# Layer three's rows of a graph stack: the neighbours' bias as one more matmul, the leaky steps as two Prelu on ScalarE

## The chip, the core and the metric

The kernel runs on one core of one Trainium2 chip (trn2), as one launch. The metric is the device time of that launch in microseconds; the time of the kernel before is the median of three runs.

## What is computed

Four graph layers run one after the other on 2048 nodes with 256 features. Each takes a layernorm and a relu of the residual x and adds its result to x. The change lies in the third, which the reference calls `_L2_gnn_ref`:

```
keep = Ab & (jnp.cumsum(Ab.astype(jnp.int32), axis=1) <= neibor_num)      # at most 64 neighbours
cnt = keep.sum(axis=1, keepdims=True).astype(X.dtype)
nb_sum = keep.astype(X.dtype) @ X
nb_mean = nb_sum / jnp.maximum(cnt, 1.0)
xj = jax.nn.leaky_relu(nb_mean @ W_nb.T + b_nb)
xi = jax.nn.leaky_relu(X @ W_line.T + b_line)
return xi + jnp.where(cnt > 0, xj, jnp.zeros((), X.dtype))
```

The slope of the leaky step is 0.01. The second layer is a mean over neighbours with two linear maps and a relu; the fourth is a gated recurrence of five steps.

## The kernel before

Every engine has its own program, written out by hand in order; engines wait for one another by counting semaphores, so the order on an engine is the order of the text. Nothing is planned or reordered by a scheduler. The residual X stays in SBUF as 16 tiles of 128 rows by 256 columns in f32. Matmul operands are f16 in two halves, a high one (a rounded copy, by ScalarE) and a low one (the remainder, by VectorE); a product of two such operands takes three matmuls for each of the two halves of the 256 inputs, six in all (`rows_tensor`, L540), and a bias is one more matmul of a matrix of ones with `brow`, whose row 0 and row 32 hold the bias' two halves (L544).

Layers two and three (`L` = 1 and 2) share their code. For each layer:

- **Sums** (`first_sums`, L495): the sums over neighbours, 256 matmuls of 512 columns, in eight PSUM banks. Four banks go first, in quarters of four tiles (32 matmuls each), so that they can begin when four tiles of the normalized rows are there. A quarter waits for its tiles' high and low halves (`h_hi`, `h_lo`). ScalarE and VectorE read the sums into QT (L526, L532). At the end TensorE also waits for SP's transposes (`turn_in`).
- **A fold** of weights for the last layer (L673, L680).
- **Rows**: 16 tiles. TensorE multiplies the tile of the normalized rows by the own weights into the left half of a bank, and that of the sums by the neighbours' weights into the right half (L540, L544); three banks take turns, and from tile 3 on it waits until tile t - 3 has been read, by both `d_sf` and `d_v`. In the same loops ScalarE and VectorE turn the results into the new X and begin the next layernorm: `norm_vector` (statistics L426, aggregate L421, a reciprocal and a product for every four tiles, L432 and L434, low half L441) and `norm_scalar` (a square root for every four tiles L450, Relu with scale and bias columns L457, high half L462), some steps behind the rows: the high half of tile t - 8 and the low half of tile t - 9 stand in step t. As soon as the low halves of four tiles are there, the next layer's sums can begin.

In layer two (`L` = 1) the rows take one ScalarE copy (L946) and two VectorE operations a tile: `value` (L1312) adds the copy to the neighbours' part times 1/degree, `join` (L1319) takes the relu and adds X. In layer three (`L` = 2) a tile takes: on ScalarE a copy with 0.01 (L941, into SF01) and a Relu with 0.99 (L943, into SF), both from the left half; on GpSimd their sum (L401) and its addition to X (L404); on VectorE `value` (L1312: the right half times 1/count, plus the neighbours' bias, which is broadcast to all rows in `bn_bc`), the leaky step (L1323) and `join` (L1327: times "has neighbours", plus X). The copies wait until GpSimd is done with the tile of two steps back (`d_u`), `join` waits for GpSimd's tile.

SP's queue holds all loads and the transposes in order (`turn`, L308): a transposing DMA for each tile as soon as its halves are there, then the write of X to DRAM (L330), the last bias row (L333) and the read back (L335). ScalarE's first work for the last layer (L965) waits for that bias row.

Of the kernel before, what the change touches and what calls it, by code (L numbers as in the profile page):

```python
# [6 lines left out]
def gnn_stack_kernel(nc, x_in, adj_t, w, out):  # L7
# [42 lines left out]
    with ctx:  # L50
# [82 lines left out]
        SF01 = at(DQ_O + 3 * K * D * 4, 2 * D, F32).rearrange("p (b d) -> p b d", b=2)  # L133
# [26 lines left out]
        bn_bc = b_row  # L160
# [59 lines left out]
        d_u = [sem(f"d_u{n}") for n in range(3)]  # L220
        b2_hi, b2_lo, d_xi, d_lr, up_a, up_b = sem("b2_hi"), sem("b2_lo"), sem("d_xi"), sem("d_lr"), sem("up_a"), sem("up_b")
# [4 lines left out]
        d_own = sem("d_own")  # L226
# [35 lines left out]
        def _(sp):  # L262
# [69 lines left out]
            sp.wait_ge(d_v[2], T)  # L332
            sp.dma_start(b_row[0:1, 0:D], w["l3_o2b"].rearrange("(a n) -> a n", a=1)).then_inc(row_in, 16)  # L333
# [19 lines left out]
        def _(pool):  # L353
# [183 lines left out]
        def rows_tensor(dst, src, wt, t, width, bias):  # L537
# [5 lines left out]
            if bias:  # L543
                mm = nc.tensor.matmul(dst, ones[:, :], brow[:, 0:width], start=False, stop=True)  # L544
# [4 lines left out]
        def _(pe):  # L549
# [15 lines left out]
            def feature_tensor(t):  # L565
# [8 lines left out]
                rows_tensor(PS[:, 6 + t % 2, 0:DC], HT0, W0, t, DC, True).then_inc(feat, 1)  # L574
# [111 lines left out]
            for L in (1, 2):  # L686
# [4 lines left out]
                else:  # L691
                    pe.wait_ge(b2_hi, 1)
                    pe.wait_ge(b2_lo, 1)
                pe.wait_ge(q_lo[L], 7)
# [9 lines left out]
                for t in range(T):  # L704
                    pe.wait_ge(q_lo[L], K * NC)
                    if t >= 3:
                        pe.wait_ge(d_v[L], t - 2)
                        pe.wait_ge(d_sf[L], t - 2)
                    rows_tensor(PS[:, BANK[t % 3], 0:D], HT, W1S if L == 1 else W2S, t, D, True)
                    rows_tensor(PS[:, BANK[t % 3], D:2 * D], QT, W1Q if L == 1 else W2Q, t, D, False)\  # L710
                        .then_inc(d_mm[L], 1)
# [96 lines left out]
            for t in range(T):  # L808
# [3 lines left out]
                rows_tensor(PS[:, t % 2, 0:D], QT, WO2, t, D, True).then_inc(o2_mm, 1)  # L812
# [3 lines left out]
        def _(act):  # L816
# [100 lines left out]
            for L in (1, 2):  # L917
                if L == 1:
                    for i in range(LN_BEGUN, LN_STEPS):
                        norm_scalar(1, HN, HT, i)  # L920

# [41 lines left out]
            act.wait_ge(row_in, 16 * 4)  # L963
# [85 lines left out]
        def _(dve):  # L1049
# [225 lines left out]
            for L in (1, 2):  # L1275
                if L == 1:
# [17 lines left out]
                    sync(degb_cp, 2)  # L1294

# [4 lines left out]
                else:  # L1300
                    state_low(6, 2, WO2)
                    sync(row_in, 16 * 3)
# [3 lines left out]
                def value(t):  # L1306

                    sync(d_mm[L], t + 1)
                    sync(d_sf[L], t + 1)
                    if t >= 2:  # L1310
                        sync(d_x[L], t - 1)
                    v.scalar_tensor_tensor(SV2[:, t % 2, :], PS[:, BANK[t % 3], D:2 * D], deg[:, 3 + L, t:t + 1],  # L1312
                                           SF[:, t % 2, :] if L == 1 else bn_bc[:, :], ALU.mult, ALU.add)\
                        .then_inc(d_v[L], 1)

                def join(t):
# [158 lines left out]
```

## Time and profile before

| | us |
|---|---|
| median of 3 runs | 1116.69 |
| lowest and highest run | 1115.75, 1121.87 |
| the profiled execution | 1118.71 |
| its span, first to last instruction | 1116.9 |
| TensorE busy in matmuls | 1037.9 (93%) |
| VectorE busy | 657.1 (59%) |
| ScalarE busy | 471.4 (42%) |
| GpSimd busy | 57.9 (5%) |

The profile's page gives busy time by engine, slices of the span, the DMA queues, the chain of work that ended last and the costliest groups of instructions. Times within the trace are microseconds from the span's start. PE is TensorE, PEld its weight load, DVE VectorE, ACT ScalarE, POOL GpSimd, SP the engine whose queue issues most DMAs; L12 is line 12 of the kernel before. Consecutive operations of an engine overlap a little, so a loop's pace is read from starts, not from durations. On the chain of waits TensorE holds 76% of the span.

### The profile page before, as it was taken

The numbers are of one execution on the slowest core, as the hardware profiler recorded it, in microseconds if no ns is written. First come the engines' busy times: TensorE is split into PE (matmuls) and PEld (weight loads), VectorE is DVE, ScalarE is ACT, GpSimd is POOL, SyncE is SP. The second block draws the span as 40 slices with busy tenths as digits, with TensorE's granted clock in tenths as the row PEclk, the third lists the DMA queues.
The fourth block names the chain that finished last, engine by engine and source line by source line (L and its number), as shares of the span: only waits on it lengthen the run. The fifth ranks groups of instructions, "written<-read, shape, count | busy, mean of one in ns | idle before, by whom it ended". The sixth has DMA issues, their size and how long they took to land.

```text
span 1116.9 us, 17499 instructions
## 1 busy us (share of the span) xinstructions
PE 1037.9 (93%) x7333; PEld 600.6 (54%) x7333; DVE 657.1 (59%) x1151; ACT 471.4 (42%) x644; POOL 57.9 (5%) x83
## 2 busy tenths in 40 slices
PE   3879988989699999979999999999999999999988
PEld 2528988889534854644444444444444444444435
DVE  5598999999951361492278216841585147702784
ACT  5558688999561161253134013411332123302333
POOL 4022110000000000350000000000000000000000
PEclk9999999999989999999999999999999999999999
DMA  8910101101250040017001100110012001200002
GB/s 151 131 42 2 40 39 54 63 39 42 62 125 1 29 74 8 1 34 193 1 10 29 39 1 1 38 38 1 1 32 45 1 1 20 43 15 1 1 0 77
DMA packets 80920, 42.51 MB, mean 38 GB/s; under 512 B 63941, under 2 KB 77769, under 8 KB 79817
## 3 DMA queue, kind: packets, MB, share of 16 engines
q1 hardware_dynamic: 77768, 37.19, 12.8%
q0 software_dynamic: 2304, 4.20, 3.8%
q8 instruction: 58, 0.95, 0.3%
q14 instruction: 22, 0.17, 0.1%
q10 hardware_dynamic: 768, 0.00, 0.0%
HBM read 35.01 MB, written 4.26 MB: 35 GB/s over the span
## 4 chain that ended last, share of the span: by engine, by line
PE 76%; DVE 10%; issue 2%; ACT 1%; DVEq 0%
PE ps L495 34%; PE ps L726 14%; PE ps L722 14%; PE ps L540 5%; PE ps L638 3%; DVE arena L1200 3%; PE ps L624 3%; DVE arena L1186 2%; DVE arena L1129 2%; PE ps L673 1%; PE ps L803 1%; DVE arena L1170 1%; DVE arena L1176 0%; PE ps L544 0%; PE ps L680 0%
## 5 line engine op out<-in xcount | busy, mean ns | idle before, releaser
L495 PE MATMUL ps<-arena 128*128 128x512 fp8e4 x1792 | 390.9, 380 | 13.6 <-DVE arena L441 13.6
L495 PEld LDWEIGHTS ps<-arena 128*128 128x128 f16 x1792 | 175.7, 98 | 226.9 <-ACT arena L462 14.3
L532 DVE SCALAR_TENSOR_TENSOR arena<-ps,arena 128x512 f16<-128x512 f32 x56 | 38.5, 691 | 263.3 <-ACT arena L526 263.2
L882 ACT ACTIVATE arena<-arena 128x2048 fp8e4<-128x2048 f32 x96 | 183.4, 1988 | 3.0 <-PE ps L638 3.0
L722 PE MATMUL ps<-arena 128*128 128x512 f16 x720 | 175.0, 379 | 0.0
L726 PE MATMUL ps<-arena 128*128 128x512 f16 x720 | 175.0, 379 | 0.0
L526 ACT ACTIVATE arena<-ps 128x512 f16<-128x512 f32 x56 | 33.0, 595 | 268.8 <-PE ps L495 268.8
L638 PE MATMUL ps<-arena 128*128 128x132 f16 x2048 | 127.9, 222 | 18.4 <-DVE arena L1129 11.6
L638 PEld LDWEIGHTS ps<-arena 128*128 128x128 fp8e4 x2048 | 120.3, 98 | 22.7 <-DVE arena L1200 8.9
L1367 DVE SCALAR_TENSOR_TENSOR ps<-degb,vcol,ps 128x512 f32<-128x512 f16 x120 | 89.0, 752 | 60.5 <-PE ps L726 60.3
L726 PEld LDWEIGHTS ps<-arena 128*128 128x128 f16 x720 | 70.5, 98 | 84.9
L722 PEld LDWEIGHTS ps<-arena 128*128 128x128 f16 x720 | 70.4, 98 | 85.0 <-issue 0.2
L982 ACT ACTIVATE arena<-ps,b_col 128x512 f32<-128x512 f32 x80 | 54.7, 687 | 112.5 <-DVE ps L1367 112.1
L540 PE MATMUL ps<-arena 128*128 128x256 f16 (+1 forms) x576 | 76.3, 280 | 11.7 <-issue 7.5
L1200 DVE TENSOR_TENSOR arena<-arena 128x512 int32<-128x512 int32 x128 | 85.3, 689 | 0.0
L540 PEld LDWEIGHTS ps<-arena 128*128 128x128 f16 x576 | 55.5, 100 | 25.0 <-issue 13.5
L624 PE MATMUL ps<-arena 128*128 128x132 f16 x1024 | 66.9, 223 | 0.0
L624 PEld LDWEIGHTS ps<-arena 128*128 128x128 fp8e4 x1024 | 62.8, 98 | 0.0
L997 ACT ACTIVATE arena<-ps,b_col 128x512 f32<-128x512 f32 x40 | 27.5, 687 | 56.8 <-DVE ps L1367 56.8
L1004 ACT ACTIVATE arena<-arena 128x512 f16<-128x512 f32 x40 | 24.6, 630 | 51.3 <-DVE arena L1401 51.3
L457 ACT ACTIVATE arena<-arena,nmr,rstd 128x256 f32<-128x256 f32 x64 | 37.9, 592 | 15.6 <-DVE arena L441 9.6
L1186 DVE TENSOR_SCALAR arena<-arena 128x2048 fp8e4<-128x2048 f32 x32 | 43.3, 1354 | 0.0
(136 smaller groups left out, 787.1 us busy)
## 6 DMA issues: line engine op xcount, KB each, us to landing
arena<-source_scores SPq DMA_DIRECT2D x8, 1024.0 KB, 4.7
arena<-in_adj_t POOLq DMA_DIRECT2D x16, 256.0 KB, 20.4
arena<-in_x SPq DMA_DIRECT2D x2, 1024.0 KB, 7.5
residual<-arena SPq DMA_DIRECT2D x1, 2048.0 KB, 7.7
arena<-residual SPq DMA_DIRECT2D x1, 2048.0 KB, 8.2
out<-arena SPq DMA_DIRECT2D x8, 256.0 KB, 2.1
arena<-arena SPq DMA_TRANSPOSE x112, 2.5
arena<-in_l_r_t SPq DMA_DIRECT2D x3, 256.0 KB, 2.8
```

Source lines behind the costliest of these rows:

```text
L495: mm = nc.tensor.matmul(PS[:, n, :], HN[:, t, s, k * P:(k + 1) * P], adj[:, t, c * CH:(c + 1) * CH], start=(t == 0 and s == 0), stop=(t == ...
L532: nc.vector.scalar_tensor_tensor(QT[:, 1, k, c * CH:(c + 1) * CH], PS[:, n, :], 1.0 / ST, QT[:, 0, k, c * CH:(c + 1) * CH], ALU.mult, ALU. ...
L540: mm = nc.tensor.matmul(dst, src[:, a, k, t * P:(t + 1) * P], wt[:, b, k, 0:width], start=(k == 0 and a == b == 0), stop=(not bias and k = ...
L624: mm = t_.matmul(dst, AT[:, t, i * P:(i + 1) * P], FT[:, 2 * g:2 * g + 2, t, :, 1, :], start=(t == 0), stop=(t == T - 1))
L638: mm = t_.matmul(acc(i), MS[:, (h * T + t) % NM, i * P:(i + 1) * P], FT[:, h, t].rearrange("p s e c -> p s (e c)"), start=(t == 0 and i % ...
L722: t_.matmul(PS[:, bank, :], WQG[gate][:, a, k, o], QT[:, b, k, c * CH:(c + 1) * CH], start=(k == 0 and a == b == 0), stop=False)
L726: mm = t_.matmul(PS[:, bank, :], WSG[gate][:, a, k, o], state[:, b, k, cols], start=False, stop=(k == K - 1 and a == 1))
L882: a_.activation(MS[:, n % NM, :], SBC[h % 2], ACT.Relu, scale=BIG, bias=BIGS[:, h, t:t + 1], saturate=False).then_inc(y_act, 1)
L982: a_.activation(dst, PS[:, gate * K + k2, :], ACT.Sigmoid, scale=1.0 / PR, bias=b_col[:, (4 + gate) * K + k2:(4 + gate) * K + k2 + 1])\
L1186: v.tensor_scalar(MS[:, n % NM, :], SBC[h % 2], NEGS[:, h, t:t + 1], None, ALU.is_gt, saturate=False)\
L1200: v.tensor_tensor(MS_BITS[:, n % NM, :], MS_BITS[:, n % NM, :], AT_BITS[:, t, :], ALU.bitwise_and)\
L1367: v.scalar_tensor_tensor(PS[:, bank, :], degb[:, c * CH:(c + 1) * CH], vcol[:, bank:bank + 1], PS[:, bank, :], ALU.mult, ALU.add)\
```

## The change

The neighbours' bias leaves VectorE. TensorE adds it by one more matmul for each tile (the second call of `rows_tensor` now has a bias too): the stationary operand is KEPT, for each node the smaller of its degree and 64 in every partition, the moving one NROW, whose rows 0 and 32 hold the two halves of the bias. So the right half of the bank holds sum plus count times bias; divided by the count it is mean plus bias, and a node without neighbours gets 0. ScalarE takes both leaky steps from PSUM with Prelu: the left half with a constant scale into SF (`d_sf`), the right half with the column 1/count as scale into SV2 (`d_v`). VectorE adds SF to X (`value`) and SV2 to X (`join`). GpSimd has no work in the rows; TensorE's wait for a bank is now for ScalarE alone, and ScalarE's wait for a free buffer is for `join` of two tiles back (`d_x`) instead of GpSimd.

Once, ahead of layer two's sums being read, the operands are prepared: SP loads the bias row ahead of layer two's transposes, GpSimd clears NROW, ScalarE writes its high half, VectorE the minimum of `degb` and 64 over 2048 columns and NROW's low half. The bias' broadcast load in SP's queue goes; the load of the last bias row takes its two waits.

```diff
-            sp.wait_ge(b2_hi, 1)
-            sp.wait_ge(b2_lo, 1)
-            sp.dma_start(bn_bc[:, :], w["l2_bn"].rearrange("(a n) -> a n", a=1).to_broadcast([P, D]))\
-                .then_inc(row_in, 16)
...
+            sp.dma_start(NROW_F[0:1, :], w["l2_bn"].rearrange("(a n) -> a n", a=1)).then_inc(bn_in, 16)
...
-            for t in range(T):
-                pool.wait_ge(d_xi, t + 1)
-                pool.wait_ge(d_sf[2], t + 1)
-                g.tensor_tensor(SF[:, t % 2, :], SF[:, t % 2, :], SF01[:, t % 2, :], ALU.add)\
-                    .then_inc(d_own, 1)
-                pool.wait_ge(d_own, t + 1)
-                g.tensor_tensor(X[:, t, :], X[:, t, :], SF[:, t % 2, :], ALU.add).then_inc(d_u[2], 1)
+            pool.wait_ge(m_used, H * T)
+            g.memset(NROW[:, :], 0.0).then_inc(bn_zero, 1)
...
-                    rows_tensor(PS[:, BANK[t % 3], D:2 * D], QT, W1Q if L == 1 else W2Q, t, D, False)\
-                        .then_inc(d_mm[L], 1)
+                    rows_tensor(PS[:, BANK[t % 3], D:2 * D], QT, W1Q if L == 1 else W2Q, t, D,
+                                None if L == 1 else (KEPT[:, t * P:(t + 1) * P], NROW)).then_inc(d_mm[L], 1)
...
+                    act.wait_ge(bn_in, 16)
+                    act.wait_ge(bn_zero, 1)
+                    a_.activation(NROW[0:1, :], NROW_F[0:1, :], ACT.Copy, scale=PR).then_inc(bn_hi, 1)
...
-                            act.wait_ge(d_v[1] if L == 1 else d_u[2], t - 1)
+                            act.wait_ge(d_v[1] if L == 1 else d_x[2], t - 1)
                         if L == 2:
-                            a_.activation(SF01[:, t % 2, :], PS[:, BANK[t % 3], 0:D], ACT.Copy, scale=0.01 / PR)\
-                                .then_inc(d_xi, 1)
-                            a_.activation(SF[:, t % 2, :], PS[:, BANK[t % 3], 0:D], ACT.Relu, scale=0.99 / PR)\
-                                .then_inc(d_sf[2], 1)
+                            a_.activation(SF[:, t % 2, :], PS[:, BANK[t % 3], 0:D], ACT.Prelu, scale=1.0 / PR,
+                                          alpha=0.01).then_inc(d_sf[2], 1)
+                            a_.activation(SV2[:, t % 2, :], PS[:, BANK[t % 3], D:2 * D], ACT.Prelu,
+                                          scale=deg[:, 5, t:t + 1], alpha=0.01).then_inc(d_v[2], 1)
...
+                    v.tensor_scalar(KEPT, degb[:, :], CAP, None, ALU.min).then_inc(kept_row, 1)
+                    sync(bn_hi, 1)
+                    split_low(NROW[32:33, :], NROW_F[0:1, :], PR, NROW[0:1, :]).then_inc(bn_lo, 1)
...
+                    else:
+                        sync(d_sf[2], t + 1)
+                        v.tensor_tensor(X[:, t, :], X[:, t, :], SF[:, t % 2, :], ALU.add).then_inc(d_xi, 1)
...
-                        v.scalar_tensor_tensor(SV2[:, t % 2, :], SV2[:, t % 2, :], 0.01, SV2[:, t % 2, :],
-                                               ALU.mult, ALU.max).then_inc(d_lr, 1)
-                        sync(d_lr, t + 1)
-                        sync(d_u[2], t + 1)
-                        v.scalar_tensor_tensor(X[:, t, :], SV2[:, t % 2, :], deg[:, 2, t:t + 1], X[:, t, :],
-                                               ALU.mult, ALU.add).then_inc(d_x[2], 1)
+                        sync(d_xi, t + 1)
+                        v.tensor_tensor(X[:, t, :], X[:, t, :], SV2[:, t % 2, :], ALU.add).then_inc(d_x[2], 1)
```

On VectorE, a late step of layer three's rows stood so before (a step begins with `value`; the operations on `ps` read PSUM):

```order
L1312 SCALAR_TENSOR_TENSOR arena<-ps,deg,b_row 128x256
L1323 SCALAR_TENSOR_TENSOR arena<-arena 128x256
L1327 SCALAR_TENSOR_TENSOR arena<-arena,deg 128x256
L421 BN_AGGR mv<-stats 128x2
L426 BN_STATS stats<-arena 128x6
L441 TENSOR_TENSOR arena<-arena 128x256
```

and in the changed kernel (its line numbers; L1319 is `value`, L1328 `join`, L414, L419 and L434 the layernorm's):

```order
L1319 TENSOR_TENSOR arena<-arena 128x256
L1328 TENSOR_TENSOR arena<-arena 128x256
L414 BN_AGGR mv<-stats 128x2
L419 BN_STATS stats<-arena 128x6
L434 TENSOR_TENSOR arena<-arena 128x256
```

Three row operations became two, none of which reads PSUM; the layernorm's part of the step is the same.

On ScalarE, a stretch of late steps in layer three's rows of the changed kernel (L941 and L943 are the two Prelu, L443 the square root, L450 and L455 the normalized rows and their high halves):

```order
L941 ACTIVATE arena<-ps 128x256
L943 ACTIVATE arena<-ps,deg 128x256
L443 ACTIVATE nmr<-mv,eps_c 128x4
L450 ACTIVATE arena<-arena,nmr,rstd 128x256
L455 ACTIVATE arena<-arena 128x256
L941 ACTIVATE arena<-ps 128x256
L943 ACTIVATE arena<-ps,deg 128x256
L450 ACTIVATE arena<-arena,nmr,rstd 128x256
L455 ACTIVATE arena<-arena 128x256
```

Nothing moved against the kernel before: two operations a tile at the same place, the second now with the column `deg` as its scale. The built program loads an activation table at four places, before and after, and none of them stands in the rows.

## Rows read from the trace of the kernel before

**Rows 1.** Busy time by stage: stretch, length, each engine's busy us, granted clock, DMA.
```profile
377.40:400.10 22.70, 22.70 (x211) 20.35 (x211) 19.23 (x62) 12.38 (x32) 0.00 (x0) 1.00 0.21 54
...
460.50:492.85 32.35, 24.46 (x210) 19.56 (x210) 28.51 (x70) 14.65 (x43) 21.00 (x27) 1.00 0.07 14
```

**Rows 2.** Order of time on TensorE, layers two and three: start, us, operation, idle before.
```profile
377.38 0.81 PE L540 MATMUL ps<-arena 128*128 128x256 f16 x6
...
400.08 20.24 PE L495 MATMUL ps<-arena 128*128 128x512 fp8e4 x93
...
460.49 0.82 PE L540 MATMUL ps<-arena 128*128 128x256 f16 x6
...
492.85 7.07 PE L495 MATMUL ps<-arena 128*128 128x512 fp8e4 x32 [0.24 <-DVE arena L441]
502.31 48.51 PE L495 MATMUL ps<-arena 128*128 128x512 fp8e4 x224 [2.39 <-DVE arena L441]
```

**Rows 3.** The chain that ended last, in layer three's rows: start, us, what.
```profile
461.31 0.11 PE ps L544
```

**Rows 4.** Groups of layer three's rows (460.5 to 502.3): busy us, mean ns, idle before.
```profile
L1327 DVE SCALAR_TENSOR_TENSOR arena<-arena,deg 128x256 f32<-128x256 f32 x16 | 11.3, 706 | 0.6
L1323 DVE SCALAR_TENSOR_TENSOR arena<-arena 128x256 f32<-128x256 f32 x16 | 9.4, 584 | 0.0
...
L943 ACT ACTIVATE arena<-ps 128x256 f32<-128x256 f32 x16 | 6.0, 377 | 0.0
```

**Rows 5.** The same view of layer two's rows (377.4 to 412.6).
```profile
L1319 DVE SCALAR_TENSOR_TENSOR arena<-arena 128x256 f32<-128x256 f32 x16 | 6.7, 416 | 0.0
```

**Rows 6.** Order of time on VectorE in layer three's rows.
```profile
474.75 0.41 DVE L1323 SCALAR_TENSOR_TENSOR arena<-arena 128x256 f32<-128x256 f32 x1
475.20 0.48 DVE L1327 SCALAR_TENSOR_TENSOR arena<-arena,deg 128x256 f32<-128x256 f32 x1
...
478.56 0.79 DVE L1323 SCALAR_TENSOR_TENSOR arena<-arena 128x256 f32<-128x256 f32 x1
479.38 0.83 DVE L1327 SCALAR_TENSOR_TENSOR arena<-arena,deg 128x256 f32<-128x256 f32 x1
...
497.64 0.47 DVE L1312 SCALAR_TENSOR_TENSOR arena<-ps,deg,b_row 128x256 f32<-128x256 f32 x1
```

**Rows 7.** Order of time on GpSimd, the same stretch.
```profile
476.79 0.72 POOL L401 TENSOR_TENSOR arena<-arena 128x256 f32<-128x256 f32 x1 [2.23 <-ACT arena L943]
```

**Rows 8.** Order of time on VectorE in layer two's rows: tiles 9, 15; tile 7's low half.
```profile
392.42 0.48 DVE L1312 SCALAR_TENSOR_TENSOR arena<-ps,deg,arena 128x256 f32<-128x256 f32 x1 [0.22 <-ACT arena L946]
...
402.05 0.48 DVE L1312 SCALAR_TENSOR_TENSOR arena<-ps,deg,arena 128x256 f32<-128x256 f32 x1
...
404.65 0.41 DVE L441 TENSOR_TENSOR arena<-arena 128x256 f16<-128x256 f32 x1
```

**Rows 9.** Order of time on ScalarE in layer three's rows.
```profile
480.98 0.60 ACT L457 ACTIVATE arena<-arena,nmr,rstd 128x256 f32<-128x256 f32 x1 [3.77 <-DVE nmr L434]
481.61 0.42 ACT L462 ACTIVATE arena<-arena 128x256 f16<-128x256 f32 x1
481.93 0.37 ACT L941 ACTIVATE arena<-ps 128x256 f32<-128x256 f32 x1
482.19 0.38 ACT L943 ACTIVATE arena<-ps 128x256 f32<-128x256 f32 x1
```

**Rows 10.** Groups of ScalarE in the first layer: with a bias column, and without.
```profile
L855 ACT ACTIVATE arena<-arena,up_c 128x128 f32<-128x128 f32 x1 | 0.4, 401 | 11.7 <-DVE arena L1094 11.7
...
L858 ACT ACTIVATE arena<-arena 128x128 f32<-128x128 f32 x1 | 0.3, 292 | 0.0
```

**Rows 11.** Order of time on ScalarE: a table load and the next square root.
```profile
300.32 1.28 ACT L450 ACT_TABLE_LOAD   x1
303.13 0.30 ACT L450 ACTIVATE nmr<-mv,eps_c 128x4 f32<-128x4 f32 x1 [1.53 <-DVE mv L421]
```

**Rows 12.** Order of time on ScalarE: layer two's first sum; after layer three's rows.
```profile
334.37 0.60 ACT L526 ACTIVATE arena<-ps 128x512 f16<-128x512 f32 x1 [7.95 <-PE ps L495]
...
522.35 0.42 ACT L965 ACTIVATE brow<-b_row 1x256 f16<-1x256 f32 x1 [13.22 <-DMA b_row<-in_l_o2b]
```

More of the change, by code:

```diff
@@ L132, in gnn_stack_kernel @@
         SV2 = at(SF_O + 2 * D * 4, 2 * D, F32).rearrange("p (b d) -> p b d", b=2)
-        SF01 = at(DQ_O + 3 * K * D * 4, 2 * D, F32).rearrange("p (b d) -> p b d", b=2)
+        KEPT = at(EX_O + 4096, N, F16)
+        NROW = at(EX_O + 4096 + N * 2, D, F16)
+        NROW_F = at(EX_O + 4096 + N * 2 + D * 2, D, F32)
+        assert EX_O + 4096 + N * 2 + D * 6 <= ARENA
         STG3 = at(DQ_O, 6 * K * D, F32).rearrange("p (m k d) -> p m k d", m=6, k=K)
@@ L219, in gnn_stack_kernel @@
         d_x = [sem(f"d_x{n}") for n in range(3)]
-        d_u = [sem(f"d_u{n}") for n in range(3)]
-        b2_hi, b2_lo, d_xi, d_lr, up_a, up_b = sem("b2_hi"), sem("b2_lo"), sem("d_xi"), sem("d_lr"), sem("up_a"), sem("up_b")
+        b2_hi, b2_lo, d_xi, up_a, up_b = sem("b2_hi"), sem("b2_lo"), sem("d_xi"), sem("up_a"), sem("up_b")
+        bn_in, bn_zero, bn_hi, bn_lo, kept_row = (sem(n) for n in ("bn_in", "bn_zero", "bn_hi", "bn_lo", "kept_row"))
         x_out, x_back = sem("x_out"), sem("x_back")
@@ L332, in _ @@
             sp.wait_ge(d_v[2], T)
+            sp.wait_ge(b2_hi, 1)
+            sp.wait_ge(b2_lo, 1)
             sp.dma_start(b_row[0:1, 0:D], w["l3_o2b"].rearrange("(a n) -> a n", a=1)).then_inc(row_in, 16)
@@ L534, in sum_vector, with rows_tensor @@
                 .then_inc(lo_sem, 1)
-        def rows_tensor(dst, src, wt, t, width, bias):
+        def rows_tensor(dst, src, wt, t, width, bias=None):
             for k in range(K):
@@ L543, in rows_tensor @@
             if bias:
-                mm = nc.tensor.matmul(dst, ones[:, :], brow[:, 0:width], start=False, stop=True)
+                mm = nc.tensor.matmul(dst, bias[0], bias[1][:, 0:width], start=False, stop=True)
             return mm
@@ L573, in feature_tensor @@
                     pe.wait_ge(feat_out, 2 * (t - 1))
-                rows_tensor(PS[:, 6 + t % 2, 0:DC], HT0, W0, t, DC, True).then_inc(feat, 1)
+                rows_tensor(PS[:, 6 + t % 2, 0:DC], HT0, W0, t, DC, (ones[:, :], brow)).then_inc(feat, 1)
             def count_tensor(t):
@@ L693, in _ @@
                     pe.wait_ge(b2_lo, 1)
+                    pe.wait_ge(bn_hi, 1)
+                    pe.wait_ge(bn_lo, 1)
+                    pe.wait_ge(kept_row, 1)
                 pe.wait_ge(q_lo[L], 7)
@@ L708, in _ @@
                         pe.wait_ge(d_sf[L], t - 2)
-                    rows_tensor(PS[:, BANK[t % 3], 0:D], HT, W1S if L == 1 else W2S, t, D, True)
-                    rows_tensor(PS[:, BANK[t % 3], D:2 * D], QT, W1Q if L == 1 else W2Q, t, D, False)\
-                        .then_inc(d_mm[L], 1)
+                    rows_tensor(PS[:, BANK[t % 3], 0:D], HT, W1S if L == 1 else W2S, t, D, (ones[:, :], brow))
+                    rows_tensor(PS[:, BANK[t % 3], D:2 * D], QT, W1Q if L == 1 else W2Q, t, D,
+                                None if L == 1 else (KEPT[:, t * P:(t + 1) * P], NROW)).then_inc(d_mm[L], 1)
                 pe.wait_ge(w3_hi, 6 if L == 1 else 8)
@@ L811, in _ @@
                     pe.wait_ge(o2_x, t - 1)
-                rows_tensor(PS[:, t % 2, 0:D], QT, WO2, t, D, True).then_inc(o2_mm, 1)
+                rows_tensor(PS[:, t % 2, 0:D], QT, WO2, t, D, (ones[:, :], brow)).then_inc(o2_mm, 1)
         @block.scalar
@@ L920, in _ @@
                         norm_scalar(1, HN, HT, i)
+                    act.wait_ge(bn_in, 16)
+                    act.wait_ge(bn_zero, 1)
+                    a_.activation(NROW[0:1, :], NROW_F[0:1, :], ACT.Copy, scale=PR).then_inc(bn_hi, 1)
+                else:
+                    act.wait_ge(deg_rd, 6)
                 if L == 1:
@@ L962, in _ @@
                     a_.activation(brow[0:1, 0:D], b_row[0:1, 0:D], ACT.Copy, scale=PR).then_inc(b2_hi, 1)
-            act.wait_ge(row_in, 16 * 4)
+            act.wait_ge(row_in, 16 * 3)
             act.wait_ge(d_mm[2], T)
@@ L1294, in _ @@
                     sync(degb_cp, 2)
+                    sync(m_used, H * T)
+                    v.tensor_scalar(KEPT, degb[:, :], CAP, None, ALU.min).then_inc(kept_row, 1)
+                    sync(bn_hi, 1)
+                    split_low(NROW[32:33, :], NROW_F[0:1, :], PR, NROW[0:1, :]).then_inc(bn_lo, 1)
                 if L == 1:
@@ L1306, in value @@
                 def value(t):
[L1308 to L1314, printed above, removed]
+                    if L == 1:
+                        sync(d_mm[1], t + 1)
+                        sync(d_sf[1], t + 1)
+                        if t >= 2:
+                            sync(d_x[1], t - 1)
+                        v.scalar_tensor_tensor(SV2[:, t % 2, :], PS[:, BANK[t % 3], D:2 * D], deg[:, 4, t:t + 1],
+                                               SF[:, t % 2, :], ALU.mult, ALU.add).then_inc(d_v[1], 1)
+                    else:
+                        sync(d_sf[2], t + 1)
+                        v.tensor_tensor(X[:, t, :], X[:, t, :], SF[:, t % 2, :], ALU.add).then_inc(d_xi, 1)
                 def join(t):
```

3 lines of the change are left out of this document (removed).

## The prediction

> **What bounds the kernel now.** I read the profile in this order: the table by stage, TensorE's order of time, VectorE's and GpSimd's rows beside each other, then the groups for durations. The table by stage compares two stages that compute the same sixteen row tiles: layer two's keeps TensorE busy for all of its 22.70 us, layer three's for 24.46 of 32.35 us [rows 1], at a granted clock of 1.00 (2.4 GHz) in both. So layer three's rows are held up by something else, and the clock isn't it.
>
> TensorE's order of time puts numbers on it [rows 2]. Layer two: rows from 377.38, next sums from 400.08 without a gap, 22.70 us or 1.42 a tile. Layer three: rows from 460.49, the first quarter of the next sums from 492.85 (32 matmuls), then a stall of 2.39 us, and only from 502.31 an unbroken run. From 460.49 to 502.31 are 41.82 us.
>
> The cause stands on VectorE. Where GpSimd rests (2.23 us idle before its addition at 476.79 [rows 7]), VectorE's leaky step L1323 takes 0.41 us and the weighted addition L1327 0.48; with GpSimd running they take 0.79 and 0.83 [rows 6]. Means: 0.584 and 0.706 [rows 4]. Layer two, without GpSimd, does a VectorE row step of this width in 0.416 [rows 5]. TensorE may not overwrite a bank until VectorE has read the tile three before, so a VectorE step of over 1.42 us becomes TensorE's pace, and VectorE also normalizes the rows that the next sums read.
>
> **The change part by part.**
>
> *TensorE.* Sixteen more matmuls of 256 columns, one a tile, like the bias matmul L544 that costs 0.11 us on the chain [rows 3]: 16 x 0.11 = 1.76 us, on the path. If nothing stalls, the rows take 22.70 + 1.76 = 24.46 us and end at 460.49 + 24.46 = 484.95. A quarter of the sums is 32 matmuls at 48.51/224 = 0.2166 us [rows 2], 6.93 us; the second quarter then starts at 491.88 in place of 502.31. **The gain is 10.4 us**, if VectorE and ScalarE keep that pace.
>
> *VectorE.* Three row steps a tile (L1312, L1323, L1327) become two additions. No row shows an addition of two 256-column f32 tiles to an f32 one. Lower bound 0.41 (the leaky step beside a resting GpSimd [rows 6]), upper bound 0.706 (L1327, stretched [rows 4]); I take 0.42, as layer two's join L1319, also two tiles in and one out [rows 5]. Layer two's loop has as many VectorE operations a tile as the changed one, and there VectorE goes 9.63 us in six late steps, 1.6 each [rows 8]: slightly slower than TensorE's 1.53, but only in the late steps, which also write the low halves. In layer two tile 15's first row operation starts 2.0 us after TensorE's rows end (402.05 against 400.08), and tile 7's low half is written at 404.65 + 0.41 = 405.06, 5.0 us after it [rows 2, 8]. The second quarter needs that half 6.93 us after the rows' end, so 1.9 us are left. Layer three's slower rows leave a little more. Cost on the path: nothing, with 1.9 us of cover.
>
> *ScalarE.* Two operations a tile before (Copy and Relu) and after (two Prelu); the second now takes its scale from a column. Prelu isn't in the trace: lower bound the 0.377 of L943 [rows 4], upper bound 0.60, that of L457, which has columns for scale and bias [rows 9]. A column costs 0.401 - 0.292 = 0.11 [rows 10]; I take 0.38 and 0.49. A late step was, start to start, 0.63 (Relu to its copy) + 0.32 + twice 0.26 for the pair [rows 9] + 0.05 for a quarter of a square root = 1.52; with the column 1.63. Against TensorE's 1.53 ScalarE loses 0.10 in each of eight late steps, 0.8 us. It alone now frees the banks: TensorE's tile t waits for the pair of tile t - 3, two tiles or 3.06 us after that pair became possible, of which the pair and its signals need about 0.85. The 2.2 us of slack cover the 0.8 and leave 1.4. At 0.60 for each Prelu the pair grows by 0.33 a step: 2.6 us more, 1.2 past the slack; that end (1107.5) stays in the range.
>
> ScalarE's pair also waits for the join of two tiles back on VectorE; queued behind it are the normalizing steps. The join ends about 0.8 us into a VectorE step of 1.6, so the pair is asked for before VectorE needs it again.
>
> *GpSimd.* Its 32 additions go, and with them the stretching. One memset comes, long before its use.
>
> *Once only, ahead of layer two's sums.* One DMA ahead of sixteen transposes in SP's queue, a ScalarE copy of one row, a VectorE minimum over 2048 columns and one row's low half. Behind them are queued the combined weights' halves. No row prices that minimum; bound it by the cover: ScalarE sits idle for 7.95 us before the first sum's copy at 334.37 [rows 12], and the weights are needed after all the sums. Below nothing isn't possible, since the work is added. I take zero. The transposes end behind the same sums, so half a microsecond of issue is covered too. The bias' broadcast DMA that goes was waited for by VectorE only, before row steps that it no longer feeds.
>
> *Downstream.* ScalarE's next work waits until 522.35 for a bias row whose DMA is queued on SP behind the transposes and the write of the residual [rows 12]. The gates need six sums read by 502.31 + 48.51 = 550.82 [rows 2]; moved up, 540.4. Even if that DMA didn't move at all, six copies of under 0.7 us end near 527. Nothing there takes the gain back.
>
> **The sum.** The profiled execution took 1118.71 us (span 1116.9); it lies 2.0 above the median of 1116.69. 1118.71 - 10.4 = 1108.3, and in terms of the median **1106.3 us**.
>
> A rule speaks against this change. One-row evidence first: ScalarE takes a 256-column tile from PSUM in 0.377 [rows 4], VectorE's leaky step needs 0.41 from SBUF alone [rows 6]. The Trainium skill's ScalarE: Activation LUTs, Rules for kernel authors, sends relu, max and additions to VectorE, up to about three times faster per element in bf16. By it the pair would cost ScalarE some three times VectorE's 0.41, an estimate of 1.2 us each, and the time would be that of the second rival or worse; the trace doesn't agree at this shape, f32 out of PSUM.
>
> **The rivals.**
>
> 1. *VectorE's additions stay dear* (0.17 and 0.29 more, as L1323 and L1327 above 0.416). Against it: the stretching appears only beside GpSimd. A late step would be 1.6 + 0.46 = 2.06, an early one (without the low half, 0.35 less) 1.71; tile 15's first would start near 462.5 (a tile and half a microsecond in) + 8 x 1.71 + 7 x 2.06 = 490.6, and the second quarter, as now (502.31 against 497.64 [rows 2, 6]), 4.7 later: 495.3, 3.4 us behind the forecast: 1109.7. Chance 0.06.
>
> 2. *ScalarE becomes the bound*, with Prelus of 0.8 us, 0.7 start to start: a late step of 1.00 + 1.40 = 2.40, eight of them 7.0 us over TensorE's, less 2.2 of slack: 1106.3 + 4.8 = 1111.1. For it: no Prelu in the trace. Against it: no 256-column row of ScalarE is above 0.60. Chance 0.04.
>
> 3. *Slower: Prelu and the square root evict each other's table.* Each square root (three fall within the rows) would bring two table loads. One load takes 1.28 us, with the idle time behind it up to 1.28 + 1.53 = 2.81 [rows 11], though the profile puts that wait on VectorE. Six cost 7.7 to 16.9 us on ScalarE; less the 1.4 of slack left, the path loses 6.3 to 15.5 and the time is 1112.6 to 1121.8. It eats up the whole gain from (10.4 + 1.4) / 6 = 1.97 us a load. The Trainium skill's ScalarE: Activation LUTs, What ACT_TABLE_LOAD costs, gives 2.66 for every switch, which would make it 1120.9. Against it: the changed program has its table loads at the same four places as before, none in the rows. Chance 0.02.
>
> 4. *The gain doesn't arrive*: something behind the sums holds a fixed time. Against it: the 13 us of cover above, and TensorE's unbroken run from 502.31 on. 1116.7, chance 0.03.
>
> **How the numbers follow.** Forecast 0.85, rivals 0.06, 0.04, 0.02 and 0.03. About 0.5%, 5.6 us, is what a measurement can tell from no change. The forecast and rival 1 are faster by more (0.91), rivals 2 and 4 are at or within it (0.07), rival 3 at its upper end is slower (0.02). The range: upwards rival 1's 1109.7 (which takes in the dearer Prelus' 1107.5) and the 0.9 by which the lowest run lies below the median, 1110.5; downwards 1106.3 less that 0.9 and less the 2.0 between profile and median, in case the profile was the odd one: 1103.5.
>
> **What would show it.** Right: layer three's rows without idle time on TensorE, about 24.5 us from the first matmul to the next sums; those sums unbroken; VectorE's additions at 0.42; Prelus near 0.38 and 0.49; GpSimd empty there. Wrong: issue gaps in the rows (ScalarE late: rival 2; additions of over 0.5: rival 1), table loads between the rows, a stall before the second quarter, or idle time that has moved to the first gates.

## The result, and the profile after

The changed kernel took 1106.72 us (median of 4 runs, 1106.44 to 1107.6), the kernel before 1119.28 in the same comparison (4 runs, 1115.75 to 1122.59): a ratio of 0.9882, 95% interval 0.9854 to 0.9909. The forecast was 1106.3, range 1103.5 to 1110.5. The profiled execution took 1106.68, its span 1104.8.

Order of time on TensorE in the changed kernel: start, us, operation (L534 the rows, L488 the next layer's sums, L719 the first gate).

```profile
460.55 0.81 PE L534 MATMUL ps<-arena 128*128 128x256 f16 x6
...
485.00 55.42 PE L488 MATMUL ps<-arena 128*128 128x512 fp8e4 x256
540.25 1.46 PE L719 MATMUL ps<-arena 128*128 128x512 f16 x6
```

Layer three's rows and all 256 matmuls of the next sums run without a gap, where [rows 1, 2] have idle time in the rows and 2.39 us before the second quarter. In the kernel before the first gate stood here:

```profile
550.65 1.46 PE L722 MATMUL ps<-arena 128*128 128x512 f16 x6
```

From here on **the stage** is the time from layer three's first row matmul to the first gate matmul: 550.65 - 460.49 = 90.16 us before, 540.25 - 460.55 = 79.70 now. Busy time of the rows in the changed kernel (stretch, length, busy us of TensorE, its weight load, VectorE, ScalarE and GpSimd, granted clock, DMA), beside [rows 1]:

```profile
460.55:485.00 24.45, 24.45 (x226) 21.92 (x226) 19.12 (x63) 17.02 (x47) 0.00 (x0) 1.00 0.11 23
```

TensorE is busy for all of the 24.45 us, VectorE for 19.12 (28.51 of 32.35 before) and GpSimd not at all. The groups that answer to [rows 4] (busy us, mean ns, idle before):

```profile
L943 ACT ACTIVATE arena<-ps,deg 128x256 f32<-128x256 f32 x16 | 7.5, 468 | 0.0
L1319 DVE TENSOR_TENSOR arena<-arena 128x256 f32<-128x256 f32 x16 | 6.8, 424 | 9.1 <-ACT arena L941 8.9
L1328 DVE TENSOR_TENSOR arena<-arena 128x256 f32<-128x256 f32 x16 | 6.7, 418 | 0.0
L941 ACT ACTIVATE arena<-ps 128x256 f32<-128x256 f32 x16 | 6.0, 376 | 11.6 <-PE ps L538 11.6
```

The additions take 0.424 and 0.418 us, the Prelus 0.376 and, with the column as scale, 0.468. VectorE now has idle time and waits for ScalarE; ScalarE waits for TensorE: the bound has gone to TensorE.

Of the 12.1 us between the two spans, 10.46 lie in the stage. 1.70 more lie behind the first gate matmul: it is 566.25 us from there to the end before and 564.55 now, with the same work. The last rows of the program show why (before, then changed; columns as above):

```profile
1101.30:1116.90 15.60, 12.55 (x98) 9.71 (x98) 6.13 (x15) 0.00 (x0) 0.00 (x0) 0.87 0.40 136
```

```profile
1090.91:1104.80 13.89, 10.89 (x98) 8.64 (x98) 6.12 (x15) 0.00 (x0) 0.00 (x0) 1.00 0.45 152
```

The same 98 matmuls ran at a granted clock of 0.87 on average in one and 1.00 in the other, right behind a stall that both have (2.07 us before, 1.94 now). The profile shows no work of the change there; the experiments return to it.

### The profile page after: what moved, and what is told of

Read it like the earlier page. It is cut to its first block, busy times and chain, and to the rows that moved or that the text cites. A ratio compares the mean times of both kernels' runs of the same rounds, so it can differ in the third digit from the quotient of the medians.

```text
span 1104.8 us, 17458 instructions
## 1 busy us (share of the span) xinstructions
PE 1037.5 (94%) x7349; PEld 603.5 (55%) x7349; DVE 643.1 (58%) x1137; ACT 472.4 (43%) x645; POOL 32.5 (3%) x52
## 4 chain that ended last, share of the span: by engine, by line
PE 77%; DVE 9%; issue 1%; ACT 1%; DVEq 0%
PE ps L488 35%; PE ps L723 14%; PE ps L719 14%; PE ps L534 5%; PE ps L632 4%; DVE arena L1200 3%; PE ps L618 3%; DVE arena L1186 2%; DVE arena L1129 2%; PE ps L667 1%; PE ps L538 1%; DVE arena L1170 1%; DVE arena L1176 0%; ACT arena L1040 0%; PE ps L674 0%
## 5 line engine op out<-in xcount | busy, mean ns | idle before, releaser
L488 PE MATMUL ps<-arena 128*128 128x512 fp8e4 x1792 | 391.2, 381 | 10.9 <-DVE arena L434 10.9
L488 PEld LDWEIGHTS ps<-arena 128*128 128x128 f16 x1792 | 175.9, 98 | 224.2 <-ACT arena L455 11.4
L719 PE MATMUL ps<-arena 128*128 128x512 f16 x720 | 175.0, 379 | 0.0
L719 PEld LDWEIGHTS ps<-arena 128*128 128x128 f16 x720 | 70.4, 98 | 85.0 <-issue 0.2
L534 PE MATMUL ps<-arena 128*128 128x256 f16 (+1 forms) x576 | 75.0, 277 | 3.7 <-DVE arena L1431 1.9
L534 PEld LDWEIGHTS ps<-arena 128*128 128x128 f16 x576 | 55.4, 99 | 14.3 <-issue 2.9
L1069 DVE TENSOR_SCALAR arena<-ps 128x1024 fp8e4<-128x1024 f32 x32 | 37.6, 1218 | 6.5 <-PE ps L582 6.5
```

What stands on the lines that cost most here:

```text
L488: mm = nc.tensor.matmul(PS[:, n, :], HN[:, t, s, k * P:(k + 1) * P], adj[:, t, c * CH:(c + 1) * CH], start=(t == 0 and s == 0), stop=(t == ...
L534: mm = nc.tensor.matmul(dst, src[:, a, k, t * P:(t + 1) * P], wt[:, b, k, 0:width], start=(k == 0 and a == b == 0), stop=(not bias and k = ...
L719: t_.matmul(PS[:, bank, :], WQG[gate][:, a, k, o], QT[:, b, k, c * CH:(c + 1) * CH], start=(k == 0 and a == b == 0), stop=False)
```

## The experiments

All totals carry this kind of difference, so each experiment is judged by its stage, and the totals stand beside it.

| kernel | median us (runs) | ratio to before, 95% | stage us |
|---|---|---|---|
| before | 1119.28 (4) | | 90.16 |
| before, once more | 1123.45 (1) | | 91.86 |
| changed, once more | 1107.76 (4) | 0.9885 (0.9861 to 0.991) | 79.70 |
| changed, without the added matmuls | 1106.84 (4) | 0.9878 (0.9854 to 0.9902) | 77.95 |
| before without GpSimd's additions | 1115.64 (10) | 0.997 (0.9947 to 0.9992) | 87.38 |
| the same, ScalarE's copies free | 1110.05 (10) | 0.9924 (0.9903 to 0.9946) | 83.42 |
| own part's half of the change | 1117.37 (10) | 0.998 (0.9965 to 0.9994) | 87.97 |
| neighbours' half of the change | 1111.82 (10) | 0.9928 (0.9905 to 0.9951) | 81.81 |
| changed, GpSimd adding in spare buffers | 1114.84 (10) | 0.996 (0.9942 to 0.9979) | 86.91 |
| changed, GpSimd copying there | 1105.48 (4) | 0.9885 (0.9847 to 0.9922) | 79.71 |
| changed, tables made to switch | 1111.62 (10) | 0.994 (0.9919 to 0.9961) | 85.17 |
| changed, one more ScalarE read a tile | 1108.56 (1) | | 79.70 |
| changed, two more | 1109.99 (1) | | 81.02 |

**The changed kernel once more.** No edit.

> The changed kernel once more, beside the others of this set. Stage means here and in all that follow: from layer three's first row matmul to the first gate matmul of the last layer; it is 90.16 us in the kernel before (460.49 to 550.65) and 79.70 in the changed one (460.55 to 540.25). Expected: stage 79.7, time 1106.7.

The stage came out the same to a hundredth, 79.70; the time was 1107.76.

**Without the added matmuls.** `None` as the second `rows_tensor` call's bias in both layers.

> The changed kernel without its sixteen added matmuls (the neighbours' bias is left out). Theory: TensorE alone sets the pace of the changed rows, so sixteen matmuls of 0.11 us come off: stage 77.9, time 1105.0. Rival: ScalarE (1.63 a late step) or VectorE (1.6) sets the pace and TensorE's matmuls lie beside it: stage 79.7, no change.

The rows went from 24.45 to 22.70 us, the stage to 77.95: 1.75 us for sixteen matmuls. TensorE is the bound of the rows, and what it is given there is paid in full.

**The kernel before without GpSimd's additions.** ScalarE's wait, which was for GpSimd, became one for `join`:

```diff
-                g.tensor_tensor(SF[:, t % 2, :], SF[:, t % 2, :], SF01[:, t % 2, :], ALU.add)\
-                    .then_inc(d_own, 1)
...
-                g.tensor_tensor(X[:, t, :], X[:, t, :], SF[:, t % 2, :], ALU.add).then_inc(d_u[2], 1)
...
-                            act.wait_ge(d_v[1] if L == 1 else d_u[2], t - 1)
+                            act.wait_ge(d_v[1] if L == 1 else d_x[2], t - 1)
```

> The kernel before without GpSimd's 32 additions (layer three's own part is computed but not added to X); VectorE keeps its three row operations. Theory (two causes: the number of VectorE's row operations and their stretching by GpSimd): a late VectorE step of 0.39 + 0.45 + 0.40 + 0.86 = 2.10 us in place of 2.50, an early one 1.77; tile 15's first operation about 5.9 us earlier, stage 84.2. Rival one (the number alone, the stretching has another cause): stage 90.2. Rival two (GpSimd alone): no stall left, stage 77.9.

87.38, not the theory's 84.2 and not a rival's 90.2 or 77.9. The order of time on ScalarE, then on VectorE, shows a wait that this edit had brought in (L930 and L932 the copies, L1301 `value`, L1315 `join`):

```profile
473.23 0.38 ACT L930 ACTIVATE arena<-ps 128x256 f32<-128x256 f32 x1 [1.52 <-DVE arena L1315]
473.50 0.38 ACT L932 ACTIVATE arena<-ps 128x256 f32<-128x256 f32 x1
...
475.40 0.38 ACT L930 ACTIVATE arena<-ps 128x256 f32<-128x256 f32 x1 [1.34 <-DVE arena L1315]
```

```profile
472.65 0.48 DVE L1315 SCALAR_TENSOR_TENSOR arena<-arena,deg 128x256 f32<-128x256 f32 x1
...
473.97 0.48 DVE L1301 SCALAR_TENSOR_TENSOR arena<-ps,deg,b_row 128x256 f32<-128x256 f32 x1 [0.38 <-PE ps L529]
474.37 0.42 DVE L1312 SCALAR_TENSOR_TENSOR arena<-arena 128x256 f32<-128x256 f32 x1
474.82 0.48 DVE L1315 SCALAR_TENSOR_TENSOR arena<-arena,deg 128x256 f32<-128x256 f32 x1
```

`join` ends, the copies start, `value` waits for them, then the leaky step, then `join` again: a loop of 2.17 us a tile, in which each waits for the other. (The row of `value` names TensorE as its releaser; the matmuls that ended then are those of a later tile, while this tile's copies end at 473.88, just ahead of it.) So the run did not isolate GpSimd, and a second one was made.

**The same with ScalarE's copies free.** They wait for their own forerunners only:

```diff
-                            act.wait_ge(d_v[1] if L == 1 else d_x[2], t - 1)
+                            if L == 2:
+                                act.wait_ge(d_xi, t - 1)
+                            act.wait_ge(d_v[1] if L == 1 else d_sf[2], t - 1)
```

> The kernel before without GpSimd's two additions, as in the earlier one, but ScalarE's copies no longer wait for VectorE's join of two tiles back, only for their own copies of two tiles back. Left out: the own part of layer three isn't added to the residual. Theory: GpSimd's stretching costs the kernel before about 6.2 us on VectorE (16 x (584 - 416) and 16 x (706 - 485) ns), and the 87.4 us stage (first row matmul to first gate matmul) of the earlier kernel came from the wait for join, which closes a loop of 2.18 us a tile between ScalarE and VectorE. Then the stage is now near 84 us (83.4 to 84.8), VectorE's early steps take 1.7 us and its late ones 2.0. Rival: the loop isn't what held it, three unstretched VectorE operations cost the same as two stretched ones would, and the stage stays at 87.4 or above.

83.42, at the theory's lower end. An early step is 1.70 us on VectorE (two starts of `value`, L1302), and nothing is stretched:

```profile
468.44 0.47 DVE L1302 SCALAR_TENSOR_TENSOR arena<-ps,deg,b_row 128x256 f32<-128x256 f32 x1
468.83 0.41 DVE L1313 SCALAR_TENSOR_TENSOR arena<-arena 128x256 f32<-128x256 f32 x1
469.28 0.49 DVE L1316 SCALAR_TENSOR_TENSOR arena<-arena,deg 128x256 f32<-128x256 f32 x1
...
470.14 0.47 DVE L1302 SCALAR_TENSOR_TENSOR arena<-ps,deg,b_row 128x256 f32<-128x256 f32 x1
```

**GpSimd's share of the loss was 90.16 - 83.42 = 6.74 us.** The run takes away the waits for GpSimd too, but the kernel before has only one of size in its rows (ScalarE for L404, 1.04 us at 469.48), and the stretching alone nearly makes up the sum. The same two operations as in [rows 4], without GpSimd:

```profile
L1316 DVE SCALAR_TENSOR_TENSOR arena<-arena,deg 128x256 f32<-128x256 f32 x16 | 7.8, 485 | 0.6
L1313 DVE SCALAR_TENSOR_TENSOR arena<-arena 128x256 f32<-128x256 f32 x16 | 6.7, 416 | 0.0
```

Sixteen times 0.706 - 0.485 and 0.584 - 0.416 make 6.2 us on VectorE. The step from there to the change, 83.42 - 79.70 = 3.72, is the rest of the change: in the main what three unstretched VectorE operations a tile cost over two, less the 1.75 us that the new matmuls cost. The division holds for this order of the two steps.

**Each half alone.** The own part's half: Prelu and one VectorE addition instead of ScalarE's two copies and GpSimd, the neighbours as before. The neighbours' half: matmul, Prelu and addition, the own part as before on ScalarE and GpSimd.

```diff
+                def own(t):
+                    sync(d_sf[2], t + 1)
+                    v.tensor_tensor(X[:, t, :], X[:, t, :], SF[:, t % 2, :], ALU.add).then_inc(d_u[2], 1)
```

> Half of the change: the own part by one Prelu on ScalarE and one addition on VectorE, GpSimd empty; the neighbours' part as before (broadcast bias, three VectorE operations), so four VectorE row operations a tile. Theory (two causes): late step 2.10 + 0.34 = 2.44, early 2.11, nothing gained to speak of: stage 89.4, time 1116. Rival one (the number alone): four operations are worse than three, stage 95 or more. Rival two (GpSimd alone): stage 77.9, time 1105.

> The other half: bias by matmul and one Prelu for the neighbours' part, VectorE left with one row operation; the own part as before (Copy and Relu on ScalarE, two additions on GpSimd). Theory (two causes, and ScalarE's slack of 2.2 us): VectorE's one stretched operation keeps a late step under 1.5, ScalarE's three operations make its late step 1.89 against TensorE's 1.53, eight times 0.36 less 2.2: stage 80.4, up to 82 if GpSimd's two additions (1.6 a tile) hold a buffer; time 1107.5. Rival two (GpSimd alone): stage near 90.

The first gives 87.97, 1.4 under its expectation, the second 81.81, inside its expectation. The own part's half takes GpSimd away but puts a fourth operation on VectorE: its early steps are 2.03 us, so VectorE remains the bound. The neighbours' half takes two operations off VectorE; its `join` still meets GpSimd (0.573 us on average) and ScalarE has three reads a tile, so that TensorE waits for it in the late steps, and the rows take 26.42 us, 1.97 more than in the changed kernel. The gains, 2.19 and 8.35, add up to 10.54 against 10.46 together, but not because each half does the same in the other's absence.

**GpSimd given work again.** In the changed kernel GpSimd makes two additions a tile, or two copies, from and into buffers that nothing else uses:

```diff
+            for t in range(T):
+                pool.wait_ge(d_sf[2], t + 1)
+                for n in range(2):
+                    if t:
+                        pool.wait_ge(d_x[0], 2 * (t - 1) + n + 1)
+                    g.tensor_tensor(spare_out[:, n, :], spare_in[:, 0, :], spare_in[:, 1, :], ALU.add).then_inc(d_x[0], 1)
```

For the copies the last line is `g.tensor_copy(spare_out[:, n, :], spare_in[:, n, :])`.

> The changed kernel with 32 additions of two 256-column f32 tiles on GpSimd, on spare memory, in the rhythm in which it worked before; nobody waits for them. Theory: VectorE's two additions are stretched again, to a mean of 0.55 to 0.7; the price worked out for the first rival of the prediction, 3.4 us at most: stage 80 to 83.1. Rival one (the stretching had another cause than GpSimd): additions stay at 0.42, stage 79.7.

> The same with 32 copies (one input) in place of the additions on GpSimd. If any GpSimd access to memory stretches VectorE's two-input operations: as with the additions, stage 80 to 83.1. If two inputs on both sides are needed: additions at 0.42, stage 79.7.

Additions that no one waits for cost 7.21 us of stage (86.91 - 79.70), more than twice the 3.4 at the most that had been expected. A late step on VectorE beside them (L1329 and L1338, `value` and `join`, are the additions, L424 and L429 the statistics):

```profile
491.15 0.95 DVE L1329 TENSOR_TENSOR arena<-arena 128x256 f32<-128x256 f32 x1
492.02 0.94 DVE L1338 TENSOR_TENSOR arena<-arena 128x256 f32<-128x256 f32 x1
...
493.67 0.95 DVE L1329 TENSOR_TENSOR arena<-arena 128x256 f32<-128x256 f32 x1
```

Both additions take 0.94 to 0.95; the step is 2.52 us. In the early steps GpSimd works without a break (its row first: ten additions of 0.89). There VectorE's `join` takes 0.95, `value` keeps its 0.43, and so do the statistics, which read one input. Behind them a reciprocal of four columns with one input keeps its 0.16, and the product with two inputs (L437) takes 0.72 where it takes 0.16 in the changed kernel:

```profile
469.01 8.86 POOL L411 TENSOR_TENSOR arena<-arena 128x256 f32<-128x256 f32 x10 [0.84 <-ACT arena L951]
```

```profile
471.11 0.95 DVE L1338 TENSOR_TENSOR arena<-arena 128x256 f32<-128x256 f32 x1
471.98 0.17 DVE L424 BATCH_NORM_AGGREGATE mv<-stats 128x2 f32<-128x6 f32 x1
472.09 0.43 DVE L429 BATCH_NORM_STATS2 stats<-arena 128x6 f32<-128x256 f32 x1
...
476.04 0.16 DVE L435 RECIPROCAL rstd<-nmr 128x4 f32<-128x4 f32 x1
476.23 0.72 DVE L437 SCALAR_TENSOR_TENSOR nmr<-mv,rstd 128x4 f32<-128x4 f32 x1
```

So what GpSimd adds is a wait of 0.53 to 0.56 us, as long for four columns as for 256, and not a slower rate. The Trainium skill's SBUF — State Buffer, SBUF: two separate sides, says that VectorE and GpSimd share a pair of SBUF ports as an exclusive lock, held for the whole instruction, and that a VectorE operation with two SBUF inputs needs it against a GpSimd one that reads SBUF. The rows agree in that two-input operations wait, though not each of them, and one-input ones don't; that the lock lasts for a whole GpSimd instruction, which the profile shows as 0.89 us, they don't show. The expectation had taken its size from the means of [rows 4], in which some operations meet a resting GpSimd; here GpSimd is released by the same event as VectorE's first addition, and one of the two additions waits in most early steps, both in most late ones (means 0.632 and 0.880). ScalarE, which waits for `join`, hands the delay on: TensorE waits 0.8 to 0.9 us three times for L953 in the rows, and 1.14 and 1.90 ahead of the first two quarters of the sums.

With copies the stage stays at 79.71, but the condition that had been set for it (79.7 would mean that only two-input GpSimd work stretches) was too simple:

```profile
L411 POOL COPY arena<-arena 128x256 f32<-128x256 f32 x32 | 17.2, 563 | 178.5 <-ACT arena L951 178.5
...
L1338 DVE TENSOR_TENSOR arena<-arena 128x256 f32<-128x256 f32 x16 | 9.2, 576 | 0.0
L1329 DVE TENSOR_TENSOR arena<-arena 128x256 f32<-128x256 f32 x16 | 8.0, 497 | 7.2 <-ACT arena L951 6.9
```

The additions do stretch, to 0.576 and 0.497 on average; GpSimd's copies are shorter (0.563 against 0.886), and TensorE has no idle time in the rows: VectorE's room in the changed kernel covers it.

**Tables made to switch.** An Exp of one column ahead of each square root of the layernorm that is begun in layer three's rows:

```diff
+                if L == 3:
+                    nc.scalar.activation(idle_out[:, (i - 6) // 4:(i - 6) // 4 + 1], eps_c[:, :], ACT.Exp)
```

> The changed kernel with an Exp of one column ahead of each square root of layer three's rows, so that each square root brings two table loads: what the prediction's third rival would have cost. By its working, six loads of 1.28 to 2.81 us fall within the rows, plus three Exp of some 0.3, less 1.4 of slack: 7.2 to 16.4 us, stage 86.9 to 96.1, time 1114 to 1123. If ScalarE had more slack than worked out, less: under 85.

85.17, under the expected range. ScalarE loads twice for each square root, and none stands between a square root (L446) and the next Prelu (L944), so in this program Prelu and the square root need no switch between them:

```profile
480.79 1.28 ACT L445 ACT_TABLE_LOAD   x1
482.08 0.20 ACT L445 ACTIVATE idle_out<-eps_c 128x1 f32<-128x1 f32 x1
482.29 1.28 ACT L446 ACT_TABLE_LOAD   x1
483.58 0.30 ACT L446 ACTIVATE nmr<-mv,eps_c 128x4 f32<-128x4 f32 x1
483.79 0.58 ACT L453 ACTIVATE arena<-arena,nmr,rstd 128x256 f32<-128x256 f32 x1
484.40 0.42 ACT L458 ACTIVATE arena<-arena 128x256 f16<-128x256 f32 x1
484.72 0.36 ACT L944 ACTIVATE arena<-ps 128x256 f32<-128x256 f32 x1
```

Two loads and the Exp put 2.79 us between a Prelu and its square root. Of the pairs that begin before the second quarter (472.59, 480.79, 490.32) the first costs TensorE little (the early steps have room), the third 0.42 us, and the second 2.86 of stall and then more:

```profile
485.55 1.27 PE L537 MATMUL ps<-arena 128*128 128x256 f16 x6 [2.86 <-ACT arena L946]
...
497.76 48.51 PE L491 MATMUL ps<-arena 128*128 128x512 fp8e4 x224 [0.42 <-ACT arena L458]
```

```profile
485.55:489.40 3.85, 3.85 (x20) 2.82 (x21) 3.81 (x15) 3.73 (x10) 0.00 (x0) 0.56 0.17 34
```

Six matmuls took 1.27 instead of 0.81: behind the stall the granted clock was 0.56, near the level of 1.2 GHz, for 3.85 us. The rows, 29.34 us long against 24.45, lose 2.03 beyond the stall, most of it here: these 20 matmuls take 2.18 us at the pace of the changed kernel's rows (24.45 us for 224).

**One and two more ScalarE reads a tile.** A copy of the left half into a spare buffer, between the two Prelus, so that the second Prelu comes later:

```diff
+                            for n in range(1):
+                                a_.activation(spare_out[:, t % 2, n, :], PS[:, BANK[t % 3], 0:D], ACT.Copy)
```

> The changed kernel with one more ScalarE copy of 256 columns from PSUM for each tile of layer three's rows, between the two Prelu, into spare memory. Theory (ScalarE's late step 1.63 against 1.53, slack 2.2 us): late step 1.91, eight times 0.38 less 2.2 is 0.8: stage 80.5, first gaps on TensorE near tile 14. If the slack is larger than 3 us: stage 79.7, no gap.

> The same with two more copies a tile. Theory: late step 2.19, eight times 0.66 less 2.2 is 3.1: stage 82.8. If the slack is larger: less than 81.

One more costs nothing (79.70), two cost 1.32 (81.02), of which the rows take 25.55 - 24.45 = 1.10. Both lie under what was expected, for one reason: TensorE's last tile waits for the pair of tile 12, and only the late steps of tiles 8 to 11 stand ahead of that pair. With two more, the pairs of tiles 8 and 12 begin here:

```profile
474.83 0.39 ACT L942 ACTIVATE arena<-ps 128x256 f32<-128x256 f32 x1 [0.23 <-PE ps L539]
...
483.52 0.37 ACT L942 ACTIVATE arena<-ps 128x256 f32<-128x256 f32 x1
```

That is 8.69 us for four tiles, 2.57 over TensorE's 4 x 1.53. The pair of tile 8, with the copies in it, ends at 476.13 and TensorE begins tile 11, which needs its bank, at 477.69: 1.56 us of slack, some 0.1 of it for the signal. So 1.0 to 1.1 us are lost, as measured. With one more, the four steps take 7.62 us (476.39 to 484.01), 1.50 over, and the slack is 479.25 - 477.42 = 1.83: nothing is lost.

**The kernel before once more**, for its end.

> The kernel before once more, for a second profile of its end. In the first profile the time from the first gate matmul to the end of the span was 566.25 us, with a granted clock of 0.87 over the last 15.6 us; in the changed kernel 564.55 us with 1.00 over the last 13.9. If these 1.7 us belong to the change, it is 566.2 again; if an execution has one or the other whatever the kernel, 564.55 can turn up here. The stage from layer three's first row matmul to the first gate matmul is 90.2 us by either.

The time from the first gate to the end was 567.13, neither of the two values named, so this profile does not show the short end in the kernel before. What it shows is another place: its stage was 91.86. The first 5.5 us of the sums behind the 2.39 us stall, in this run and then in the first profile of the same program:

```profile
504.54:510.00 5.46, 5.46 (x18) 2.19 (x19) 2.63 (x8) 5.28 (x12) 0.00 (x0) 0.69 0.51 79
```

```profile
502.31:508.00 5.69, 5.69 (x27) 2.62 (x28) 2.62 (x8) 5.50 (x13) 0.00 (x0) 1.00 0.56 76
```

Eighteen matmuls in 5.46 us, 27 in 5.69: behind the same stall the clock fell in one execution and not in the other, and that cost 1.7 us. Over all profiles the time behind the first gate was 564.55 to 564.61 in four (the changed kernel twice, with copies on GpSimd, with one more read) and 566.18 to 567.13 in the other ten. No kernel with the stage's stalls had the short end, but neither had the one without the added matmuls, which has no stall; whether the change has a part in it stays open.

## Why the prediction came out right

**TensorE: right, to a hundredth.** 24.46 us forecast for the rows, 24.45 measured; 1.76 for the new matmuls, 1.75 by the run without them. The second quarter no longer waits, and the first gate comes 10.40 us sooner, as forecast.

**VectorE: right.** 0.42 forecast, 0.424 and 0.418 measured. Tile 15's first row operation and tile 7's low half, beside [rows 8]:

```profile
486.43 0.42 DVE L1319 TENSOR_TENSOR arena<-arena 128x256 f32<-128x256 f32 x1 [0.21 <-ACT arena L941]
...
488.97 0.41 DVE L434 TENSOR_TENSOR arena<-arena 128x256 f16<-128x256 f32 x1
```

Six late steps took 9.94 us (from 476.49), 1.66 each instead of 1.6. The half is there at 489.38, the second quarter's turn comes at 485.00 + 6.93 = 491.93: 2.5 us of cover, 1.9 forecast.

**ScalarE: the price right, the slack that is left too small.** 0.38 and 0.49 forecast, 0.376 and 0.468 measured; a late step 1.57 and a quarter of a square root, 1.62 against 1.63. The term that was mis-sized is "0.10 in each of eight late steps, 0.8 us": only four of the eight stand ahead of the release that TensorE's last tile needs, and from the pair of tile 8 (474.50) to that of tile 12 (481.00) ScalarE loses 0.38 us to TensorE's 4 x 1.53. The slack of 2.2 was right (the pair of tile 8 ends at 475.25, tile 11 begins at 477.36: 2.11), so 1.6 to 1.7 are left instead of 1.4, and a whole further read a tile, 0.38 us, is free. That moved the forecast by nothing, but rival 2's 1111.1 and the dearer Prelus' 1107.5 were too high by it.

**GpSimd: right that its additions were the cause, and only part of the gain.** The prediction spoke of stretching and of three operations becoming two without dividing the gain. In the order in which it was taken apart it divides into 6.74 us for GpSimd and 3.72 net for the rest.

**Once only: right.** The minimum took 0.69 us, and ScalarE's idle time ahead of the first sum's copy is 7.22 us in place of 7.95 [rows 12]: the preparation used up 0.7 of the cover.

```profile
321.33 0.69 DVE L1296 TENSOR_SCALAR arena<-degb 128x2048 f16<-128x2048 f16 x1
```

**Downstream: right.** ScalarE's work for the last layer begins at 510.00 instead of 522.35, 12.35 us sooner.

**The sum: in part luck, by two errors that offset each other.** The forecast of 1106.3 lies 0.4 us from the measured 1106.72. But the median of the first three runs, 1116.69, was low: with one more it was 1119.28, and in the three other sets of several runs 1118.2 to 1120.15. The profiled 1118.71 was no odd execution but the middle. From there the forecast is 1108.3, and the changed kernel's profile lies 1.6 below that, because its end ran at full clock. Between the medians the gain is 12.6 us, not 10.4. A part of that can be the clock: the kernel before runs anywhere from 1115 to 1124, the changed one from 1104.9 to 1108.9, and the second profile of before has 1.7 us of slow clock behind a stall that the changed kernel no longer has. How much of the 2 us this makes up on average wasn't measured. The two ends of the range are each 0.1 off by their own terms (1110.6 and 1103.4), and nothing hangs on it.

**The rivals.** Dear additions: not here, but GpSimd's work can make them so, and then for 7.21 us rather than 3.4. ScalarE as the bound: it would need two more reads a tile. Table loads: none stand in the rows; made to switch, with an Exp beside them, they cost 5.47, under the 6.3 to 15.5 forecast, since part of them is hidden. A gain that doesn't arrive: it arrived. The rule against the change (the Trainium skill's ScalarE: Activation LUTs, Rules for kernel authors) doesn't fit here: VectorE was the full engine, and ScalarE's Prelu out of PSUM takes 0.376 us (0.468 with the column) where VectorE's operations on the same tile take 0.42 to 0.48.

## What to carry to other kernels

Look at the same operation with a neighbouring engine at rest and at work before counting its cost: VectorE's 0.41 was 0.79 beside GpSimd, and having the own part's additions on GpSimd (stage 90.16) cost more here than Prelu and one addition on VectorE (87.97). When a loop is bound by TensorE, count the late steps only up to the release that its last tile needs. A run that takes work away must not put a new wait in its place, or it measures the wait.

## What the runs showed of the hardware that was not expected

- GpSimd's one-input copies stretch VectorE's two-input additions too, from 0.42 to 0.50 and 0.58 us, and its two-input additions to 0.95 when they fall together, while VectorE's statistics of the same tile keep 0.43. A two-input operation on four columns took 0.72 in place of 0.16: GpSimd adds a wait, not a slower rate.
- A table load held ScalarE for 1.28 us and nothing behind it: the next operation began 0.01 us after its end. The idle time behind the load in [rows 11] was a wait for VectorE, as the profile says, and the upper price of 2.81 us in the third rival was none.
- Behind stalls of 2.4 to 2.9 us the granted clock fell to 0.69 and 0.56 for 5.5 and 3.9 us in two executions (in part or nearly all at 1.2 in place of 2.4 GHz), and not in a third: the kernel before took 1.7 us longer for it in one execution than in another.
